# Two rounds of seven blocks side by side in the middle node phase of a graph network, with the gates on ScalarE alone

## The diff under test

The loop runs 7 times (`TURNS`), and each pass does two rounds, h = 0 and 1. Each has its own `xb`, `xn`, `x1`, `out`, `ff`, `eb`, `sT`, `vT`, `v2T` and so on, and half of PSUM: banks 4h to 4h+3. On every engine each step is queued for h = 0, then for h = 1, then the next step. Further:

- Four banks can't hold the wide map of seven blocks, so that map, and the turning of the hidden rows, is done for four blocks (`LOW`) and then three (`HIGH`). DVE takes LOW and HIGH out with two instructions each; the vector gates are one instruction instead of seven.
- Gates: ACT does exp, ln(1 + .), exp(-.) in a chain; DVE's addition and reciprocal are gone.
- `conv_rows` writes to `eb`, not to a buffer of its own, so ACT waits for the store of `eb` before it makes the next gates.
- The sums' division for the next pass stands ahead of `conv_rows`; it doesn't wait for `xb`.
- SP loads `xb` for both rounds ahead of the weights, and for the next pass as soon as the second sum has read it. Stores are waited for by the engine that writes the buffer again, not by SP.
- PE waits for `h_done` of a round's last pass before it turns into its banks again.

```diff
+    TURNS = NODE_ITERS // 2
+    LOW, HIGH = range(0, 4), range(4, NB)
...
+                for h in range(2):
+                    sp.dma_start(xb[h][:, :, :], xr[h]).then_inc(sem[h]["x_ready"], 16)
...
+                def load(i, h):
+                    hold(sp, sp_passed, (sem[h]["summed2"], i + 1))
+                    sp.dma_start(xb[h][:, :, :], xr[2 * i + 2 + h]).then_inc(sem[h]["x_ready"], 16)
...
+                def wide(i, h, c, blocks, mapped):
+                    b, n = blocks[0], len(blocks)
+                    wait(dve, h, mapped, i)
+                    p, r = banks[:, 4 * h:4 * h + n, :], slice(b, b + n)
+                    v.tensor_tensor(ff[h][:, r, 0:F1S], p[:, :, 0:F1S], bc(f1_b[:, :], 1, n), ALU.add)
+                    return v.tensor_tensor(ff[h][:, r, F1S:], p[:, :, F1S:F1S + F1V], bc(at[h][:, r], 2, F1V), ALU.mult)
+
+                def wide_end(i, h, c):
+                    c.link(wide(i, h, c, HIGH, "mapped_high"))
+                    v.tensor_tensor(ff[h][:, :, 0:F1S], ff[h][:, :, 0:F1S], bc(at[h][:, :], 2, F1S), ALU.mult)\
+                        .then_inc(sem[h]["ffs_done"], 1)
+
+                def gate(i, h, c):
+                    wait(dve, h, "exped", i)
+                    v.tensor_tensor(ff[h][:, :, 0:P], ff[h][:, :, 0:P], eb[h][:, :, 0:P], ALU.mult)
+                    fv = ff[h][:, :, F1S:].rearrange("p b (c d) -> p b c d", d=D)
+                    v.tensor_tensor(fv, fv, bc(eb[h][:, :, P:F1S], 3, D), ALU.mult).then_inc(sem[h]["gated"], 1)
...
+                def round_pair(i, more):
...
+                    for h in range(2):
+                        first_sum(i, h, c[h])
+                    for h in range(2):
+                        first_norm(i, h, c[h])
+                    for h in range(2):
+                        wide(i, h, c[h], LOW, "mapped_low").then_inc(sem[h]["ff_low"], 1)
+                    for h in range(2):
+                        wide_end(i, h, c[h])
+                    for h in range(2):
+                        gate(i, h, c[h])
+                    for h in range(2):
+                        second_sum(i, h, c[h])
+                    for h in range(2):
+                        second_norm(i, h, c[h])
+                    if more:
+                        for h in range(2):
+                            divide(i + 1, h, c[h])
+                    for h in range(2):
+                        conv_rows(i, h, c[h])
...
+                def gates(i, h, c):
+                    wait(act, h, "ffs_done", i)
+                    act.wait_ge(sem[h]["stored_h"], 16 * (i + 1))
+                    c.link(s.activation(eb[h][:, :, :], ff[h][:, :, 0:F1S], ACT.Exp, scale=-1.0))
+                    c.link(s.activation(eb[h][:, :, :], eb[h][:, :, :], ACT.Ln, bias=1.0))
+                    s.activation(eb[h][:, :, :], eb[h][:, :, :], ACT.Exp, scale=-1.0).then_inc(sem[h]["exped"], 1)
...
+                with pe.Fori(0, TURNS) as i:
+                    for h in range(2):
+                        hold(pe, pe_passed, (sem[h]["h_done"], i + 1))
+                        turn(i, h, "ns_done", xn, "turned1")
+                    for h in range(2):
+                        two_maps(i, h, 3, FEAT, proj_s, proj_v, "out1", "projected")
+                    for h in range(2):
+                        turn(i, h, "normed", xn, "turned2")
+                    for h in range(2):
+                        wide_map(i, h, LOW, "out2", "mapped_low")
+                    for h in range(2):
+                        wide_map(i, h, HIGH, "ff_low", "mapped_high")
+                    for h in range(2):
+                        turn_hidden(i, h, LOW, "gated", "turned_low")
+                    for h in range(2):
+                        turn_hidden(i, h, HIGH, "out_low", "turned_high")
+                    for h in range(2):
+                        narrow_map(i, h)
+                    for h in range(2):
+                        turn(i, h, "xl_done", out, "turned4")
+                    for h in range(2):
+                        two_maps(i, h, 2, CONV_ROW, l1_s, l1_v, "out4", "mapped3")
```

More of the change, by code:

```diff
@@ L1149, in phase_nodes_mid @@
         attr_sb = a.sb("attr_sb", [P, BLOCKS])
[L1150 to L1156, removed]
@@ L1165, in bank3, with two @@
-        def bank3(first, b, n=FEAT):
-            return banks[:, (first + b // 3) % 8, b % 3 * n:b % 3 * n + n]
-        def groups(first, per=3):
+        def two(name, shape):
+            return [a.sb(f"{name}{h}", shape) for h in range(2)]
+        at = two("at", [P, NB])
+        xb, cs, xn, x1, out = (two(n, [P, NB, FEAT]) for n in ("xb", "cs", "xn", "x1", "out"))
+        ff, eb = two("ff", [P, NB, F1S + F1V]), two("eb", [P, NB, F1S])
+        mu, stat, log = two("mu", [P, NB]), two("stat", [P, 2, NB]), two("log", [P, 2, NB])
@@ L1217, in _ @@
+                dve.wait_ge(weights, 16 * W)
                 v.tensor_scalar(l1_s[:, :], l1_s[:, :], float(S) ** -0.5, None, ALU.mult)
                 v.tensor_scalar(l1_v[:, :], l1_v[:, :], float(V) ** -0.5, None, ALU.mult)
[L1219 to L1268, removed]
-                        last = v.tensor_tensor(ho[:, b:b + n, :], banks[:, bank, 0:n * CONV_ROW].rearrange("p (b f) -> p b f", b=n),
-                                               bc(at[:, b:b + n], 2, CONV_ROW), ALU.mult)
-                    last.then_inc(q("h_done"), 1)
-                    c.close()
@@ new lines, in turn, with two_maps @@
+                        last = t.transpose(banks[0:S, 4 * h + b // 4, cols], src[h][:, b, 0:S], ident[:, :])
+                    last.then_inc(sem[h][done], 1)
+                def two_maps(i, h, per, n, ws, wv, ready, done):
+                    wait(pe, h, ready, i)
+                    for b in range(NB):
+                        p = banks[:, 4 * h + b // per, b % per * n:b % per * n + n]
+                        cols = slice(b * P, b * P + P)
+                        t.matmul(p[:, 0:S], sT[h][0:S, cols], ws[:, :], start=True, stop=True)
+                        last = t.matmul(p[:, S:n], vT[h][:, cols], wv[:, :], start=True, stop=True)
+                    last.then_inc(sem[h][done], 1)
@@ new lines, in wide_map @@
+                def wide_map(i, h, blocks, ready, done):
+                    wait(pe, h, ready, i)
+                    for n, b in enumerate(blocks):
+                        p = banks[:, 4 * h + n, :]
+                        cols = slice(b * P, b * P + P)
+                        t.matmul(p[:, 0:F1S], sT[h][0:S, cols], f1_s[:, :], start=True, stop=True)
+                        last = t.matmul(p[:, F1S:F1S + F1V], vT[h][:, cols], f1_v[:, :], start=True, stop=True)
+                    last.then_inc(sem[h][done], 1)
@@ new lines, in turn_hidden, with narrow_map @@
+                def turn_hidden(i, h, blocks, ready, done):
+                    wait(pe, h, ready, i)
+                    for k, (lo, hi) in enumerate(((0, P), (F1S, F1S + VD), (F1S + VD, F1S + 2 * VD))):
+                        for n, b in enumerate(blocks):
+                            last = t.transpose(banks[0:hi - lo, 4 * h + k, n * P:n * P + P], ff[h][:, b, lo:hi], ident[:, :])
+                    last.then_inc(sem[h][done], 1)
+                def narrow_map(i, h):
+                    wait(pe, h, "out3", i)
```

250 lines of the change are left out of this document (159 added, 91 removed).

## What the kernel has to compute

```
ps, pv = eq_lin(ns, nv, proj)                  # 64x64 and 32x32 per axis
x = node_input + merge(ps, pv)
s2, v2 = eq_ln(x, ln2)                         # scalars: mean and variance; vectors: variance
fs, fv = eq_lin(s2, v2, f1)                    # 64 -> 192 scalars, 32 -> 64 vectors
fs = fs * a0;  fv = fv * a0
sc = silu(fs[:, :128])
fv = fv * sigmoid(fs[:, 128:])
os_, ov = eq_lin(sc, fv, f2) * a0              # 128 -> 64, 64 -> 32
x = layernorm(node_input + x + merge(os_, ov))
h_s, h_v = x_s @ lin1_ws * a, x_v @ lin1_wv * a   # table for the second layer's gathers
```

## Where the time went without the edit

| | us |
|---|---|
| median of 3 runs | 12285.94 |
| the profiled execution's own time | 12286.25 |
| its span | 12284.4 |
| PE busy over the span | 8811.9 (72%) |
| DVE busy | 8307.3 (68%) |
| ACT busy | 5973.8 (49%) |
| POOL busy | 6391.2 (52%) |
| mean granted TensorE clock | 0.848 |

### One profiled run, no edit

One profiled execution on the slowest core, in us unless ns is written; L12 is line 12 of the kernel. 1 busy time (PEld: TensorE's weight loads), 2 busy tenths in 40 slices (PEclk: granted clock), 3 DMA queues, 4 the chain that ended last, 5 costly groups with the idle time before them and its releaser, 6 DMA issues. The chain is left out here.

```text
span 12284.4 us, 201080 instructions
## 1 busy us (share of the span) xinstructions
PE 8811.9 (72%) x51550; PEld 7117.1 (58%) x51550; DVE 8307.3 (68%) x20853; ACT 5973.8 (49%) x14810; POOL 6391.2 (52%) x5659
## 2 busy tenths in 40 slices
PE   2478888888888888817774444458888888888866
PEld 1256666666666666617773333346666666666656
DVE  3268888777777777767784333347777777777754
ACT  0167777776777777700000000026666666666642
POOL 0077777777777777718871000015555555555520
PEclk7589999999999999958885555569999999999988
DMA  1133333333333333325551000014444444444443
GB/s 34 49 95 106 104 106 104 105 104 104 104 104 104 105 103 106 103 90 174 173 176 41 18 18 12 18 56 144 146 146 143 146 144 146 145 145 144 147 121 107
DMA packets 1025152, 1301.80 MB, mean 106 GB/s; under 512 B 356442, under 2 KB 662016, under 8 KB 1024516
## 3 DMA queue, kind: packets, MB, share of 16 engines
q1 hardware_dynamic: 773636, 838.93, 21.1%
q0 software_dynamic: 251136, 459.61, 14.6%
HBM read 830.83 MB, written 467.10 MB: 106 GB/s over the span
## 5 line engine op out<-in xcount | busy, mean ns | idle before, releaser
L1460 POOL DMA_INDIRECT conv_src<-conv_table,conv_pair x1872 | 1933.6, 1033 | 1711.5 <-DVE conv_prod L1623 1125.0
L1551 ACT ACTIVATE conv_scaled<-conv_onehot,conv_pair 128x128 f32<-128x128 f32 x5592 | 1659.2, 387 | 1251.2 <-DVE conv_onehot L1589 1211.8
L573 POOL DMA_INDIRECT att_dstg<-dst_table,att_rec x1680 | 1804.5, 1074 | 511.9 <-issue 508.6
L573 POOL DMA_INDIRECT att_srcg<-src_table,att_rec x1680 | 1780.8, 1060 | 528.5 <-issue 499.4
L632 PE MATMUL att_banks<-att_ident,att_ch 128*128 128x128 f32 (+1 forms) x5004 | 724.4, 282 | 768.1 <-ACT att_chT L721 768.1
L632 PEld LDWEIGHTS att_banks<-att_ident,att_ch 128*128 128x128 f32 (+1 forms) x5004 | 559.2, 139 | 978.5 <-ACT att_chT L721 867.2
L1493 PE MATMUL conv_banks<-conv_w_last,conv_hid 64*128 64x224 f32 x1858 | 625.2, 418 | 627.2 <-DVE conv_prod L1623 626.5
L1506 PE MATMUL conv_banks<-conv_prod,conv_onehot 128*128 128x192 f32 x3712 | 1070.3, 372 | 0.0
L1086 PE MATMUL attend_banks<-attend_wm,attend_onehot 128*128 128x168 f32 x4160 | 752.2, 350 | 385.7 <-POOL attend_wm L1067 164.7
L645 PE MATMUL att_banks<-att_w_b,att_chT 128*128 128x224 f32 x3328 | 1020.8, 389 | 0.0
L1633 DVE SCALAR_TENSOR_TENSOR conv_acc<-conv_acc,conv_keep,conv_banks 128x320 f32<-128x320 f32 x1856 | 898.0, 508 | 121.7 <-PE conv_banks L1515 120.2
(11 more groups left out here) (339 smaller groups left out, 22924.5 us busy)
## 6 DMA issues: line engine op xcount, KB each, us to landing
agg<-conv_acc SPq DMA_DIRECT2D x928, 288.0 KB, 2.9
attend_msg<-messages SPq DMA_DIRECT2D x520, 320.0 KB, 3.0
messages<-att_msg SPq DMA_DIRECT2D x416, 320.0 KB
conv_pair<-in_conv_rec SPq DMA_DIRECT2D x944, 70.0 KB
att_es<-in_att_es SPq DMA_DIRECT2D x212, 256.0 KB, 3.1
conv_src<-conv_table,conv_pair POOLq DMA_INDIRECT x1872
out_row<-agg SPq DMA_DIRECT2D x14, 2016.0 KB, 10.1
att_srcg<-src_table,att_rec POOLq DMA_INDIRECT x1680
```

The source lines that it names most:

```text
L573: g.indirect_dma_start(out=rows[slot][:, u, :], out_offset=None, in_=table[:, :], in_offset=bass.IndirectOffsetOnAxis(ap=rec[q][:, UNIT * ...
L1460: g.indirect_dma_start(out=src[q][:, u, 0, :], out_offset=None, in_=x_table[:, :], in_offset=bass.IndirectOffsetOnAxis(ap=ends[q][:, u // ...
L1551: last = s.activation(scaled[h][:, u, d, :], onehot[h][:, u, :], ACT.Copy, scale=geo[q][:, u // 2, u % 2, PLANE_AT[d]:PLANE_AT[d] + 1])
```

## Timing with the edit

The edit saved 6.9% of the run time.

The changed kernel took 11440.59 us (median of 4, 11422.98 to 11457.57); the kernel before, run beside it, 12286.12 (4 runs, 12283.43 to 12288.8). The ratio is 0.9312, with a 95% interval of 0.9298 to 0.9326.

What follows compares the result with a forecast made beforehand. The chain bounds the kernel before, PE the changed one: a pair takes PE's work 108.7 plus idle 30.1, less 9.5 for the clock, taken as 130; seven passes save 729.7 us, giving 11556.5, range 11480 to 11650.

Steps and rivals of the forecast that it cites:

- The first norm: After the projection: PE idle 8.3 us a pass, as the first sum of h = 1 lies under nothing.
- the gates: After the wide map: PE idle 5.7 us for h = 0 and 1.4 for h = 1, in sum 7.1 a pass.
- the start of a pass: Turning h = 0, then h = 1, 3.26 us each; ACT's copies lie under the other round's transposes, PE idle 0.
- rival 4: Slower than before: PSUM read while PE writes its other half stretches instructions, 104 us a pair to eat the gain; chance 2%.
- Rival 3: No overlap: an unseen wait makes rounds run one behind the other, only the chain shortens, 14 rounds 1442, total 12084; chance 4%.
- What the clock gives: Longer transpose runs bring four 3.4 us stretches of 2.4 GHz a pair, saving 12, less 2.5 already counted: 9.5 us.
- four places: Where two rounds' transposes follow each other: 6.5 us in three places, and a fourth with 42 hidden transposes almost without gap.
- the second sum's 11.35: Length in us of DVE's second sum: 13.26 from narrow map's end to last transposes, less root's wait and norm.
- The second norm: After the narrow map: the norm of h = 0 stands behind h = 1's second sum, PE idle 14.7 us, largest left.
- Rival 2: The clock stays up once PE is mostly busy; covers shrink, idle about 42, 97.6 a pair, phase 687, total 11329; chance 8%.
- The argument against it: Last node phase's map uses all 128 rows; here maps of 64 and 96 rows kept clock at 0.50 through ten busy microseconds.
- The signs: What would show it: `xb` loads 130 us apart, PE busy over 75%, no other wait over 2 us, clock 0.55 to 0.6.

Runs made afterwards that it cites:

- Experiment 1: The changed kernel, with each map of h = 0 also waiting for ACT's copies of h = 1, a pause between transposes and map; 11572.47 us, phase 965.7.
- experiment 2: The changed kernel with PE's three idle places of a pass filled with transposes of the identity into an unused bank; 11474.71 us, phase 867.1.
- experiment 9: The changed kernel with only the 64-row maps widened to 96 by zero rows, none on 128; 11310.41 us, phase 673.8.

## Looking back

### Why the prediction was too high

**What held.** The bound is PE plus three idle places a pass, in the order of the queues that the prediction walked. The first norm cost 8.4 us (8.3 forecast), the gates 6.9 (7.1), the start of a pass nothing, and no load or store showed (57 us were allowed). The reads of PSUM took 0.96 and 0.76 us (0.96 and 0.75 estimated), and 551 ns stayed 551, so rival 4 (contention) fell. Rival 3 fell too: without overlap the phase would have been 1442 us, and it is 810.6.

**The step that failed: "What the clock gives".** It took one stretch of 3.4 us in each of four places and 9.5 us a pass; PE's work was to be 108.7 - 9.5 = 99.2. The four places were right, the length was not: the stretches last 6.8 to 13.7 us in the pass shown, and PE's work is 79.4, 19.8 less. The share of 2.4 GHz in the phase rose from 4% to (0.68 - 0.5)/0.5 = 36%, where 0.55 to 0.6 had been named as the mean. The error was to carry the length of a stretch over from the earlier trace rows, where PE waited for ACT's copies just after the transposes. These waits are rows of the kernel before that the prediction's list of PE's waits ("all for DVE") leaves out:

```profile
PE mid_banks L1322 <- ACT mid_vT L1284: 53.6, 28, 1.9
PE mid_banks L1348 <- ACT mid_v2T L1304: 39.1, 14, 2.8
PE mid_banks L1336 <- ACT mid_vT L1297: 34.5, 14, 2.5
```

They sum to 127 us, of which some 9 are left in the kernel after. The prediction named such a wait for its effect on work, but not as what might have ended the stretch. Experiment 1 put pauses of this size back, and PE's work became 676.67/7 = 96.7 us a pass, near the 99.2 forecast. It didn't get there as the forecast did: the stretches stayed longer than 3.4 us, with part of their time in the pauses. Two smaller slips hardly moved the sum: by the earlier trace rows (mean 0.54) the rise came at the end of 6926, not in its middle, and the second sum's 11.35 should be 13.26 - 0.51 - 1.32 = 11.43.

**The second norm.** It waited 19.2 us, not 14.7: its cover, the narrow map of h = 1, ran 4.8 us instead of 9.3. Rival 2 had this mechanism, the covers that shrink when the clock is up, and it came in part. So a pass was 14.8 us shorter than forecast: PE's work took 19.8 less, this wait 4.5 more, ACT's copies behind shorter transposes 1.2 more, and the forecast of 130 had been rounded up from 129.3.

**Rival 2 itself** gave 97.6 us a pass; 115.2 lies between it and the forecast. The argument against it was half right: experiments 2 and 9 show that the maps which mix 64 and 96 rows do let the clock fall, while the same maps with 96 rows throughout don't. So it isn't the use of all 128 rows that counts, as the argument had it.

**The signs.** No wait for `xb`: right; its loads came 113 to 117 us apart, not 130. PE busy over 75% of the phase: wrong, 555.79/811.81 = 68%, because its work shrank more than its waits. No other wait over 2 us: right after the first pass.

**Behind the phase.** 834 us come from the phase (730 forecast) and 29 from untouched code, which the prediction put at zero. The cause of the 29 stays open.

Of the rules that were weighed: the clock rose inside a run that was nothing but transposes (granted clock 0.67 at 6686.79) and stayed at 1.00 through 19 us of them (experiment 2). The Trainium skill ("TensorE: Matmul & The Clock Gate", Part 4, PE-mode transpose) says that the full clock doesn't engage for transposes; the traces differ, and the measurement decides.

In experiment 9 loads with 96 rows throughout overlapped each other at a pitch of 0.22 us, and the one at 6827.80 began 0.21 us before the matmuls ahead of it ended (an end that the profile models); in the kernel after, loads of 64 and 96 rows followed each other at 0.36 to 0.39 without overlap, and the one at 6666.70 began 0.07 us before that end. The Trainium skill (same page, Part 3, "The mechanism") holds that a weight load overlaps a running matmul only where the row groups differ, though it also names a background weight buffer as a way around that. Taken alone, the first does not fit these loads, all of the same 96 rows, and the measurement decides.

**Left open:** why the wide map kept 2.4 GHz for 11 us in the kernel after but 2 us in experiment 2, and the projection and l1 maps only 5.4; why loads of 64 and 96 rows don't overlap and those of 96 and 128 do; and whether a staggered order of the two rounds would cover the second norm, which wasn't tried.

### What to carry over

Once two chains are laid side by side, the bound engine's speed is no longer the one that the trace of before shows: ask what ended each fast stretch, and whether the change takes that away. A cover that gets faster uncovers what it hid, so the idle terms have to be worked out again at the new speed. And before counting on the clock, look at the pitch of the weight loads (the time from the start of one to the next): 32 zero rows, which took the mix of 64 and 96 out of three maps, saved 137 us of this phase (811 to 674) with no instruction more in the loop.

### What the runs showed of the hardware

- Alternating 64 and 96 rows of weights costs a map about a third of its speed at either clock: 28 instructions took 9.07 us against 6.29 on 128 rows at 1.2 GHz, and at 2.4 GHz the loads came every 0.36 to 0.39 us against 0.22 to 0.23 with 96 rows throughout. I had taken the rows of a small map to cost nothing.
- Such a map can run at 1.2 GHz while PE is busy without a gap (26.27 us in experiment 1), and lets a clock that is up fall within it (experiment 2). A busy PE is not enough for 2.4 GHz.
- A reciprocal on 1344 elements takes 8.55 us on DVE, 6.4 ns an element; three ACT steps of 1.32 us, two of them added, replace it and the addition.
